# Reordering VectorE's transposes, additions and splits in a fused attention and FFN kernel

**Profiler page.** One profiled execution on the slowest core, in us unless ns is written; L12 is line 12 of the kernel. 1 busy time (PEld: TensorE's weight loads), 2 busy tenths in 40 slices (PEclk: granted clock), 3 DMA queues, 4 the chain that ended last, 5 costly groups with the idle time before them and its releaser, 6 DMA issues.

```text
span 836.6 us, 17829 instructions
## 1 busy us (share of the span) xinstructions
PE 801.6 (96%) x6952; PEld 414.8 (50%) x6952; DVE 657.7 (79%) x1308; ACT 690.4 (83%) x748; POOL 359.4 (43%) x660
## 2 busy tenths in 40 slices
PE   3899998999999999999999999999999999999996
PEld 2534544545454454545445454454544555454453
DVE  6997989768997689967899588994989768973353
ACT  3788887888888888888878888788887888878884
POOL 2434543435443364433635344353543535443351
PEclk9999999999999999999999999999999999999999
DMA  6898566873758655696538765596566864712302
GB/s 219 198 216 165 150 178 170 145 170 124 186 152 180 137 172 119 171 196 142 174 87 203 169 161 152 133 171 164 141 182 171 141 165 146 170 27 51 64 1 38
DMA packets 248434, 123.41 MB, mean 148 GB/s; under 512 B 198504, under 2 KB 215456, under 8 KB 247456
## 3 DMA queue, kind: packets, MB, share of 16 engines
q1 hardware_dynamic: 245872, 121.07, 61.0%
q10 hardware_dynamic: 2480, 1.22, 0.5%
HBM read 81.30 MB, written 40.95 MB: 146 GB/s over the span
## 4 chain that ended last, share of the span: by engine, by line
PE 72%; DVE 24%; DMA 1%; issue 1%; ACT 1%; SPq 0%; DVEq 0%
PE o_ps L603 23%; PE work L624 21%; PE work L646 15%; PE scores L583 13%; DVE w_lo L786 4%; DVE w_first L822 3%; DVE xt_lo L786 3%; DVE xt_w L822 2%; DVE w_hi L783 2%; DVE o_sb L857 2%; DMA xn<-x 1%; DVE o_sb L861 1%; DVE acc L864 1%; DVE xt_hi L783 1%; DVE v_ones L794 1%
## 5 line engine op out<-in xcount | busy, mean ns | idle before, releaser
L496 ACT ACTIVATE probs<-scores 128x1024 f32<-128x1024 f32 x576 | 558.2, 1024 | 99.0 <-PE scores L583 98.8
L488 POOL TENSOR_SCALAR_AFFINE_SELECT probs<-probs 128x256 f32<-128x256 f32 x512 | 240.2, 490 | 430.9 <-ACT probs L496 422.8
L603 PE MATMUL o_ps<-probs,v_ones 128*17 128x512 f32 (+3 forms) x3072 | 282.9, 488 | 0.0
L583 PE MATMUL scores<-q_stack,k_stack 64*128 64x512 f16 (+3 forms) x1536 | 183.6, 328 | 1.2 <-ACT probs L496 1.1
L583 PEld LDWEIGHTS scores<-q_stack,k_stack 64*128 64x128 f16 x1536 | 58.9, 93 | 172.8 <-ACT probs L496 117.6
L603 PEld LDWEIGHTS o_ps<-probs,v_ones 128*17 128x17 f32 x3072 | 71.7, 97 | 133.2 <-issue 123.8
L857 DVE STREAM_TRANSPOSE o_sb<-o_ps 128x512 f32<-128x512 f32 x64 | 45.7, 714 | 99.6 <-PE o_ps L603 99.1
L475 POOL CAST g_hi<-gelu 128x512 fp32r<-128x512 f32 x128 | 113.4, 915 | 23.9 <-ACT gelu L511 23.3
L624 PE MATMUL work<-xt_hi,w_hi 128*128 128x512 f32 x256 | 106.9, 417 | 13.1 <-DVE o_sb L871 10.5
L887 DVE TENSOR_TENSOR g_lo<-gelu,g_hi 128x512 fp32r<-128x512 f32 x128 | 116.1, 974 | 0.0
L646 PE MATMUL work<-g_hi,w_hi 64*128 64x512 f32 x512 | 109.1, 422 | 0.0
(11 more groups left out here) (73 smaller groups left out, 605.2 us busy)
## 6 DMA issues: line engine op xcount, KB each, us to landing
q_dram<-xt_pair SPq DMA_DIRECT2D x31, 512.0 KB, 4.6
q_stack<-q_dram SPq DMA_DIRECT2D x62, 256.0 KB, 4.1
k_stack<-k_dram SPq DMA_DIRECT2D x124, 128.0 KB, 4.0
w<-w1t SPq DMA_DIRECT2D x8, 1024.0 KB, 7.4
k_dram<-xt_pair SPq DMA_DIRECT2D x16, 512.0 KB, 3.1
acc<-x SPq DMA_DIRECT2D x32, 256.0 KB, 6.2
out<-acc SPq DMA_DIRECT2D x126, 64.0 KB, 2.3
xn<-x SPq DMA_DIRECT2D x30, 256.0 KB, 4.2
```

What stands on the lines that cost most here:

```text
L488: pool.affine_select(out=blk, in_=blk, compare_op=ALU.is_ge, fill=0.0, base=0, pattern=[[0, 2], [1, P]], channel_multiplier=-1).then_inc(m ...
L496: act.activation(probs[:, slot % RING, 2 * half:2 * half + 2, :].rearrange("p h q -> p (h q)"), scores[:, half, :], ACT.Exp, scale=EXP_SCA ...
L583: last = pe.matmul(scores[:, half, h * BANK + at:h * BANK + at + n], k_stack[rows, g % 2, half, kb * P:(kb + 1) * P], q_stack[rows, g % 2, ...
L603: last = pe.matmul(o_ps[VW * j:VW * j + VC, half, q0 % BANK:q0 % BANK + n], v_ones[:, kb, heads_of(g).start + 2 * j, :], probs[:, slot % R ...
```

**Starting point.**

| what | value |
|---|---|
| median of 3 runs | 837.2 us (836.98 to 837.47) |
| profiled execution, its own time | 838.33 us |
| span in the profile | 836.6 us |
| granted TensorE clock | 0.998 |
| TensorE matmuls busy | 801.6 us (96%) |
| VectorE busy | 657.7 us (79%) |
| ScalarE busy | 690.4 us (83%) |
| GpSimd busy | 359.4 us (43%) |
| DMA queue q1 | 61.0% of 16 engines |
| a load of transposed xn, issue to landing | 2.8 us median, 64 KB |
| VectorE: scaling the odd rows, adding m1 | 0.31 us, 3.25 us |
| VectorE: evacuating a slot (four instructions) | 2.1 us |
| VectorE: turning a `work` bank | 0.72 us |

**Computes.**

```python
xn = layernorm(x)                     # x: (8, 1024, 256) float32
# attention: 16 heads of 16, q = k = v = xn, causal softmax
w = einsum('bhqd,bhkd->bhqk', q, k) / sqrt(16); w = softmax(causal(w))
attn = einsum('bhqk,bhkd->bhqd', w, v)
# ffn with two low-rank-like products taken from 16 tokens of each batch
even, odd = xn[:, 1:17][:, ::2], xn[:, 1:17][:, 1::2]
m1 = outer(even[:, :4], odd[:, :4])   # per batch, (1024, 256)
m2 = outer(even[:, 4:], odd[:, 4:])   # per batch, (256, 1024)
h = gelu(xn @ (W1 + scale * m1).T + b1)
out = x + attn + h @ (W2 + scale * m2).T + b2
```

**Modification.** The pairs of eight pieces of VectorE's preparation are changed, and the split of the first half of w2 for the next batch, in pair 17, is put ahead of the evacuation in that pair. No instruction is added or removed.

```diff
-LN_STATS, LN_RSTD, LN_APPLY, TURN_XN, SPLIT_PAIR, ADD_B2 = 1, 3, (3, 4), (4, 6), (10, 11), (7, 7)
-SCALE_ODD, ADD_M1, SPLIT_XT, SPLIT_M1, ADD_M2, COPY_V, SPLIT_M2 = 9, 9, 13, 14, (15, 16), 16, (17, 0)
+LN_STATS, LN_RSTD, LN_APPLY, TURN_XN, SPLIT_PAIR, ADD_B2 = 1, 3, (3, 4), (4, 5), (9, 9), (7, 7)
+SCALE_ODD, ADD_M1, SPLIT_XT, SPLIT_M1, ADD_M2, COPY_V, SPLIT_M2 = 7, 7, 11, 13, (14, 15), 16, (17, 0)
...
+                    if p == SPLIT_M2[0] and more:
+                        dve.wait_ge(w2_half_free, b + 1)
+                        split_m2(0)
                     if b == 0 and p == 1:
                         dve.wait_ge(acc_in[0], 16 * QUARTERS)
                     if b == 0 and p == FIRST_B2:
                         for t in range(DT):
                             add_b2(0, t)
                     if p not in bursts(b) and not end:
                         evac_slots()
-                    if p == SPLIT_M2[0] and more:
-                        dve.wait_ge(w2_half_free, b + 1)
-                        split_m2(0)
```

**Estimate beforehand.** The prediction took TensorE to bound the kernel, busy 96% of the span. From 837.2 us it took 10.5 of boundary waits and added about 17 of new waits: 843.7, given as 843 us, range 829 to 851.

**After the run.** Change in run time: +2.0%.

The changed kernel takes 853.7 us (median of 4 runs, 850.6 to 859.8) against 837.3 us before: ratio 1.0202, 95% interval 1.0142 to 1.0262. It is slower by 16.4 us, or 2.0%.

A forecast was written before the change was run, and what follows sets the result against it.

The forecast's parts named there:

- TensorE is the bound, so its waits decide: Whole kernel: TensorE is busy 96% of the span, so almost every wait of it is paid.
- The change takes 10.5 us of waiting away at the batch boundary: First ffn1 tile at each batch boundary: its 1.49 us wait for the ffn2 bank's transpose, seven times, all goes.
- the m2 addition a pair earlier and the split of w2 ahead of the evacuation: Batch boundary: both leave VectorE's path to the late transpose, the split running while VectorE would wait for the attention slot.
- The loads land about 480 and TensorE waits 2.0 to 3.0 us in each batch, 17 us in all: Pair 7: VectorE awaits transposed xn, turns the first bank by 486.2 against 483.60 wanted; seven new waits, about 17 us.
- The sum 837.2 - 10.5 + 17 = 843.7 us: Whole kernel: time before, less the boundary waits, plus the new waits of TensorE, given as 843 us.
- The other moves fit in idle time: Pairs 9 to 14: the moved casts and splits fit in idle time, as their consumers are pairs away.

**Why the prediction was wrong.**

The main cause of the loss: scaling the odd rows and adding m1 for the next batch were put in pair 7, ahead of VectorE's turns of the two FFN banks (the transposes that empty them) in pair 8. VectorE works in order, so it waited there for the loads of the transposed xn (29.8 us in seven batches), spent 3.4 to 3.9 us a batch on the addition, and turned the banks late. TensorE, the bound of the kernel, waited for them 18.7 us in all, and ran part of the work behind the four longest waits at 1.2 GHz. With both steps one pair later, behind the turns (and the second pair split in pair 10), the kernel took 829.3 us instead of 853.7; with only these two steps moved early in the kernel before, it took 872.1 instead of 837.2.

- *TensorE is the bound, so its waits decide.* Right. In the profiles the span grew by 13.8 us: TensorE's idle time by 7.6 us and its busy time by 6.2.
- *The change takes 10.5 us of waiting away at the batch boundary.* Right for the change as a whole: no such wait is left in the changed kernel, nor in the one with scaling and m1 behind the turns, which was 8.3 us faster than before (837.6 to 829.3). The reason forecast for it, the m2 addition a pair earlier and the split of w2 ahead of the evacuation, is not the whole of it. With the additions of m2 one pair earlier alone, seven waits of 1.22 us stayed and the kernel took 835.5 us. VectorE had no gap there in the 24 us before the turn, so the order of split and evacuation, which both precede it, could not have helped. In the changed kernel VectorE was done with the m2 addition 3.3 us before the slot was ready and ran the split in that time, as forecast; it had that lead from other moves as well, and which of them gave it was not tried.
- *The loads land about 480 and TensorE waits 2.0 to 3.0 us in each batch, 17 us in all.* Right in the sum, 18.7 us or 2.67 us a batch, and partly by terms that offset each other. The forecast of 2.6 us for one wait was worked out from a landing at 479.8; from the 480.5 named beside it, it would be 3.3, outside the 2.0 to 3.0. In the batch shown VectorE had the rows 4.1 us before TensorE wanted the bank (at 487.08 us, against 494.11 - 2.95 = 491.16) where the forecast has 3.8 us (479.8 against 483.60), and the addition took 3.89 us instead of 3.25. The forecast was also too even: the single waits ran from 0.97 to 4.62 us, so that their sum came so near is in part luck. VectorE's waiting and working add up: with VectorE's wait for the loads kept (27.9 us) but the addition taken out from ahead of the turns, TensorE waited for them only 0.9 us.
- *The sum 837.2 - 10.5 + 17 = 843.7 us (given as 843; it rounds to 844).* This step failed. It counted the time in which TensorE stands still and left out that it comes back slower. At the four longest of the seven waits, 2.95 to 4.62 us, the granted clock went down to 1.2 GHz, matmuls started 0.43 us apart instead of 0.23, and the same 6952 matmuls were busy for 807.8 us instead of 801.6; the 59 that started at 1.2 GHz account for all of this. With it the sum is 837.2 - 10.5 + 18.7 + 6.2 = 851.6 us, beside 852.2 us for the profiled execution; the median of 853.7 us is of runs from 850.6 to 859.8 whose clocks were 0.979 to 0.988. This missing term of about 6 us put the time outside the range (829 to 851).
- *The other moves fit in idle time.* Right for the changed kernel, whose only larger waits are those for the turns, but by little: with m1 put back in pair 9, behind both pair splits that the change gathers there, TensorE waited 14.7 us for the copies of gelu and the kernel took 852.5 us.

That VectorE doesn't slip the ready evacuation past the waiting instruction is seen in the changed kernel: the slot's matmuls ended at 485.89 us, yet VectorE, idle for 5.05 us until 487.08, scaled and added first and evacuated at 491.28. The Trainium skill's page "TensorE: Matmul & The Clock Gate", section "Architectural detail: the array is 16× 32×32, not 1× 128×128", says that the queues of ScalarE and VectorE are strictly first in, first out; the trace agrees. The same page, section "Wait — 56ns, not 53.3ns?", gives 426.7 ns between the starts of 512-column matmuls at 1.2 GHz and 215.7 ns at 2.4 GHz; the trace agrees at 1.2 GHz with 0.43 us and has a little more, 0.23 us, at 2.4 GHz.

**What to carry to other kernels.**

In an engine that works in order, place preparation for later behind the instructions that another engine is about to wait for, not ahead of them; when work is put into an idle gap before such an instruction, the wait for its input and the work itself come off the same slack. When the bound engine is TensorE, count its new waits one by one rather than by their mean, since one at which the clock falls also costs the matmuls after it: here each fall added about 1.6 us of busy time (6.2 us in four). And when one step is moved back as a test, look whether the rest of the new order has filled its old place.

**What the runs showed that I had not expected.**

- A wait of about 2 us was enough for the clock to fall in some places and not in others. In the kernel with m1 back in pair 9 it fell behind six of seven waits of 1.98 to 2.25 us, and with only the addition of m1 back there behind four of seven of 1.77 to 2.25 us; in the changed kernel it didn't fall behind a wait of 1.94 us, and with m1 early in the kernel before not behind one of 3.54. Behind the 1.5 us at the batch boundary it never fell. What makes the difference was not tried.
- In one kernel most of the loss was the lower clock and not longer waits: with m1 back in pair 9, the waits of TensorE for VectorE's turns and copies of gelu rose by only 2.2 us over those of before (14.7 against 12.5), while its busy time rose by 9.6 us (811.2 against 801.6).
- The waits of VectorE for DMAs, the largest new rows in the changed kernel (28.4 us for a store, 29.8 for loads), cost little by themselves. The kernel with scaling and m1 behind the turns kept 27.0 us of the first and took 829.3 us; the one with half of the addition ahead of the turns kept 28.0 us of the first and 27.6 of the second and took 832.3. Both were faster than the kernel before.
